# A graph network with two passes over a 5120 x 5120 matrix: small inputs in two transfers, no unread products, another order for the first two panels, and y worked between two halves of a unit's turn

### Which function is being tuned?

```
# x: 5120 x 64, adj: 5120 x 5120, float32
e = [par_u0*par_u1*(diag_u * x_u @ W_u) + x_u ; par_i0*par_i1*(diag_i * x_i @ W_i) + x_i]
h = adj @ (adj.T @ e)                                  # pass 1: y = adj.T @ e, h = adj @ y
x = layernorm(x + layernorm(h)*ln_gamma + ln_beta + x)
u = tanh([x, t] @ W1 + b1) @ W2 + b2
g = adj @ x - rowsum(adj) * x                          # pass 2, then times B.T
x = layernorm(x + u + g @ B.T)
```

### What was edited?

Gamma, beta, par and t are no longer a transfer of their own that is broadcast to 128 partitions; the host lays them out in `columns`, and b2 is laid out for all partitions too. The twelve matmuls whose product nobody reads, twice in panel 0 (`spin`), are gone. The fourth unit (n = 3) now has the split of the first three (VectorE one block, ScalarE eight, GpSimd seven). For the first y, GpSimd places nothing: VectorE places five blocks, ScalarE copies y after three blocks of unit 3 and places its part after five, and unit 4 is turned ahead of y. The rows of panel 2 are loaded ahead of its third made piece. From panel 1 on, the turn of every third unit of a panel is two instructions: the first half ahead of the work on y, the second behind it.

```diff
-SPINS = {0: 6, 4: 6}
+FIRST_BEFORE_YT = 3
+FIRST_BEFORE_Y = 5
-FIRST_UNITS = 3
+FIRST_UNITS = 4
...
-            sp.dma_start(lines_sb[:, :], lines[0:2 * D + 5].partition_broadcast(P)).then_inc(small_loaded, 16)
...
-            for c in MADE:
-                load_piece(0, 2, c)
-            round_of_loads(0, first=2)
+            load_piece(0, 2, MADE[0])
+            load_piece(0, 2, MADE[1])
+            load_rows(0, 2, 0)
+            load_piece(0, 2, MADE[2])
+            round_of_loads(0, first=2, begun=True)
...
-            sp.dma_start(b2_sb, lines[2 * D + 5:3 * D + 5].partition_broadcast(P)).then_inc(b2_loaded, 16)
+            sp.dma_start(b2_sb, b2).then_inc(b2_loaded, 16)
...
 (gpsimd)
-                    if at == POOL_BEFORE_Y and u > 0 and v == (1 if u > 1 else 0):
+                    if at == POOL_BEFORE_Y and u > 1 and v == 1:
                         place_y(u)
...
 (scalar, round_of_copies)
-                            if v == 0:
-                                place(k, n, 0, ACT_BEFORE_Y)
+                            behind = FIRST_BEFORE_YT if v == 0 else 0
+                            until = FIRST_BEFORE_Y if v == 0 else ACT_BEFORE_Y
+                            if behind > 0:
+                                place(k, n, 0, behind)
                             copy_yt(k * SLOTS + u, u + 1)
-                            place(k, n, 0 if v == 1 else ACT_BEFORE_Y, ACT_BEFORE_Y if v == 1 else 2 * ACT_BEFORE_Y)
+                            place(k, n, behind, until)
                             place_y(k * SLOTS + u)
-                            place(k, n, ACT_BEFORE_Y if v == 1 else 2 * ACT_BEFORE_Y, len(ACT_BLOCKS))
+                            place(k, n, until, len(ACT_BLOCKS))
...
 (vector)
+            def turn_first_half(k, n):
+
+                u, v = divmod(n % (SLOTS * MADES), MADES)
+                dve.wait_ge(landed[u][MADE[v]], k * 16 + 16)
+                dve.wait_ge(dve_placed, made_count(k, 0, n) + (1 - MADE_BUFFERS))
+                dve.wait_ge(act_placed, made_count(k, 0, n) + (1 - MADE_BUFFERS))
+                dve.wait_ge(pool_placed, made_count(k, 0, n) + (1 - MADE_BUFFERS))
+                nc.vector.transpose(blocks_of(n)[:, 0:UNIT // 2], panel_unit(u, MADE[v])[:, 0:UNIT // 2])
+
+            def turn_second_half(k, n):
+
+                u, v = divmod(n, MADES)
+                nc.vector.transpose(blocks_of(n)[:, UNIT // 2:], panel_unit(u, MADE[v])[:, UNIT // 2:]
+                                    ).then_inc(blocks_turned, 1)
...
                         place(k, n, 0, DVE_BEFORE_Y)
                         less_last(k * SLOTS + u)
+                        turn_second_half(k, n + 1)
                         place(k, n, DVE_BEFORE_Y, len(DVE_BLOCKS))
                     else:
                         place(k, n, 0, len(DVE_BLOCKS))
-                    if not last or n + MADE_BUFFERS < SLOTS * MADES:
+                    if v == 0 and (u > 0 or not isinstance(k, int) or k > 0):
+                        turn_first_half(k, n + MADE_BUFFERS)
+                    elif not last or n + MADE_BUFFERS < SLOTS * MADES:
                         turn_blocks(k, n + MADE_BUFFERS)
...
+            turn_blocks(0, 4)
             turn_y(1, 0)
-            place_y(1, Y_DVE)
-            turn_blocks(0, 4)
+            place_y(1, Y_DVE + Y_POOL)
             less_last(1)
...
 (tensor, first_of_pair)
-                    spin(SPINS.get(at, 0))
```

More of the change, by code:

```diff
@@ L126, with gnn_kernel @@
 EARLY = 4
-def gnn_kernel(nc, adj, adj_rows, x, matrices, columns, lines, out):
+def gnn_kernel(nc, adj, adj_rows, x, matrices, columns, b2, out):
     with ExitStack() as ctx:
@@ L144, in gnn_kernel @@
         columns_sb = sb("columns_sb", [P, columns.shape[1]])
-        lines_sb = sb("lines_sb", [P, lines.shape[0] - D])
         par_prod = sb("par_prod", [P, 2])
@@ L186, in gnn_kernel @@
         w_ii = matrices_sb[:, P:2 * P]
-        widths = [P, HIDDEN, D, GROUPS * HALVES, 1, 1]
+        widths = [P, HIDDEN, D, GROUPS * HALVES, 1, 1, D, D, 4, 1]
         ends = [sum(widths[:n + 1]) for n in range(len(widths))]
[L190 to L194, removed]
+        bb, w1_sb, w2_sb, diag_sb, w1_t, b1_sb, gamma_sb, beta_sb, par_sb, t_sb = (
+            columns_sb[:, e - w:e] for w, e in zip(widths, ends))
         b2_sb = y_raw[:, 0:D]
@@ L397, in load_piece, with round_of_loads @@
                 load(k * SLOTS + slot, slot, c)
-            def round_of_loads(k, first=0, last=False):
+            def round_of_loads(k, first=0, last=False, begun=False):
                 for u in range(first, SLOTS):
@@ L403, in round_of_loads @@
                         pieces += [(k + (u + 1) // SLOTS, (u + 1) % SLOTS, c) for c in MADE]
-                    load_rows(k, u, 0)
+                    if not begun or u > first:
+                        load_rows(k, u, 0)
                     if last and u == SLOTS - 1:
@@ L485, in place_y @@
                 pool.wait_ge(y_turned, done)
-                if done > 1:
-                    pool.wait_ge(y_ready, done - 1)
+                pool.wait_ge(y_ready, done - 1)
                 for d, j in Y_POOL:
@@ L654, in _ @@
             nc.vector.memset(eps_sb[:, :], EPS).then_inc(constants_ready, 1)
-            dve.wait_ge(small_loaded, 3 * 16)
+            dve.wait_ge(small_loaded, 2 * 16)
             nc.vector.tensor_tensor(par_prod[:, 0:2], par_sb[:, 0:4:2], par_sb[:, 1:4:2],
@@ L735, in less_last @@
                 dve.wait_ge(act_placed_y, done)
-                dve.wait_ge(pool_placed_y, min(done, PANELS - 1) if isinstance(done, int) else done)
+                if not isinstance(done, int) or done > 1:
+                    dve.wait_ge(pool_placed_y, (min(done, PANELS - 1) if isinstance(done, int) else done) - 1)
                 if not isinstance(done, int) or done > 1:
@@ L901, in _ @@
                 turn_chunk(acc[:, c, :], x_front, c, x_turned)
-            pe.wait_ge(small_loaded, 3 * 16)
+            pe.wait_ge(small_loaded, 2 * 16)
             for c in range(CHUNKS):
@@ L916, in first_product @@
                 return last
-            def spin(times):
-                for _ in range(times):
-                    pe.matmul(bank_y[:, 2 * P:4 * P], ident[:, :], columns_sb[:, 0:2 * P], start=True, stop=True)
             def first_of_pair(k, u, at):
@@ L1143 @@
             .transpose(3, 1, 2, 0).reshape(P, GROUPS * HALVES),
-            w1[D].reshape(P, 1), np.asarray(L1_gnn_b1).reshape(P, 1)], axis=1),
-        "lines": np.concatenate([L0_gnn_ln_gamma, L0_gnn_ln_beta, L0_gnn_par_u, L0_gnn_par_i, L1_gnn_t, L1_gnn_b2]),
+            w1[D].reshape(P, 1), np.asarray(L1_gnn_b1).reshape(P, 1),
+            np.tile(np.concatenate([L0_gnn_ln_gamma, L0_gnn_ln_beta, L0_gnn_par_u, L0_gnn_par_i, L1_gnn_t]), (P, 1))],
+            axis=1),
+        "b2": np.tile(np.asarray(L1_gnn_b2), (P, 1)),
     }
```

### What does the profiler show before the change?

The page is one execution under the profiler, slowest core; times in us unless marked ns, Lnnn a source line. Parts: engine busy times, 40 slices in busy tenths (PEclk is TensorE's granted clock), DMA queues, the critical chain, the costliest instruction groups (busy, mean ns, idle before and its releaser), DMA issues. The chain is left out here.

```text
span 588.8 us, 10147 instructions
## 1 busy us (share of the span) xinstructions
PE 562.1 (95%) x3406; PEld 255.6 (43%) x3406; DVE 388.7 (66%) x767; ACT 274.0 (47%) x498; POOL 303.7 (52%) x529
## 2 busy tenths in 40 slices
PE   5869999999999999999999999999999999999995
PEld 5644454544554544454444444333333333333341
DVE  2998788899888899888889787378851120001234
ACT  3974776666786666777666675211112200000010
POOL 0975776667786667777667677200004783000031
PEclk9989899999999999999999999999999999999999
DMA  7999999999999999999999986779999999999994
GB/s 304 424 422 420 420 421 421 420 420 420 421 421 424 421 422 422 420 423 422 421 423 418 422 358 267 287 286 424 419 422 421 420 421 421 421 421 421 421 421 174
DMA packets 33442, 235.49 MB, mean 400 GB/s; under 512 B 3840, under 2 KB 4224, under 8 KB 4992
## 3 DMA queue, kind: packets, MB, share of 16 engines
q1 hardware_dynamic: 33408, 235.05, 96.5%
HBM read 233.73 MB, written 1.31 MB: 399 GB/s over the span
## 5 line engine op out<-in xcount | busy, mean ns | idle before, releaser
L501 POOL COPY scratch<-scratch 32x512 f32<-32x512 f32 x363 | 237.4, 654 | 86.6 <-PE bank_v L913 27.6
L569 ACT COPY scratch<-scratch 32x512 f32<-32x512 f32 x366 | 225.5, 616 | 17.6 <-DVE scratch L694 11.5
L954 PE MATMUL acc<-ring,y_sb 128*64 128x512 f32 x800 | 200.4, 598 | 4.2 <-DVE y_sb L739 3.8
L996 PE MATMUL acc<-ring,scratch 128*64 128x512 f32 x768 | 169.6, 594 | 0.5 <-DMA ring<-in_adj 0.3
L694 DVE STREAM_TRANSPOSE scratch<-ring 128x2048 f32<-128x2048 f32 x60 | 138.7, 2312 | 29.8 <-DMA ring<-in_adj 25.9
L707 DVE COPY scratch<-scratch 32x512 f32<-32x512 f32 x231 | 138.1, 598 | 3.4
L913 PE MATMUL bank_a<-scratch,e_ht 128*64 128x256 f32 x800 | 101.3, 382 | 3.3 <-POOL scratch L501 3.3
L913 PE MATMUL bank_v<-scratch,e_ht 128*64 128x256 f32 x800 | 100.2, 382 | 3.4 <-DMA scratch<-in_adj_rows 1.9
L996 PEld LDWEIGHTS acc<-ring,scratch 128*64 128x64 f32 x768 | 53.7, 137 | 108.0 <-issue 105.1
L913 PEld LDWEIGHTS bank_a<-scratch,e_ht 128*64 128x64 f32 x800 | 58.7, 138 | 66.2 <-issue 45.6
L913 PEld LDWEIGHTS bank_v<-scratch,e_ht 128*64 128x64 f32 x800 | 58.5, 138 | 63.9 <-issue 42.8
(11 more groups left out here) (81 smaller groups left out, 226.9 us busy)
## 6 DMA issues: line engine op xcount, KB each, us to landing
ring<-in_adj SPq DMA_DIRECT2D x176, 1024.0 KB, 13.9
scratch<-in_adj_rows SPq DMA_DIRECT2D x40, 1024.0 KB, 9.1
scratch<-in_adj SPq DMA_DIRECT2D x4, 1024.0 KB, 6.6
ring<-in_x SPq DMA_DIRECT2D x1, 1280.0 KB, 5.5
out_rows<-e_ht SPq DMA_DIRECT2D x5, 256.0 KB, 7.3
scratch<-in_x SPq DMA_DIRECT2D x1, 1024.0 KB, 4.8
scratch<-in_x SPq DMA_DIRECT2D x1, 256.0 KB, 2.6
columns_sb<-in_columns SPq DMA_DIRECT2D x1, 181.0 KB, 5.5
```

The costliest lines, as they stand in the source:

```text
L501: last = nc.gpsimd.tensor_copy(quadrant_column(made_unit(n), r, q), quadrant_column(blocks_of(n), q, r))
L569: last = nc.scalar.copy(quadrant_column(made_unit(n), r, q), quadrant_column(blocks_of(n), q, r))
L954: last = pe.matmul(acc[h * D:(h + 1) * D, c, :], y_sb[:, f * D:(f + 1) * D], piece(u, c, f, h), start=first and f == 0, stop=False, skip_g ...
L996: last = pe.matmul(acc[h * D:(h + 1) * D, c, :], weights[:, f * D:(f + 1) * D], early_piece(c, f, h) if early else piece(u, c, f, h), star ...
```

### How long did it take before?

| | us |
|---|---|
| median of 3 runs | 590.98 (590.35 to 591.88) |
| profiled execution, its own time | 590.62 |
| its span | 588.8 |
| busy: PE / DVE / ACT / POOL | 562.1 / 388.7 / 274.0 / 303.7 |
| DMA | 235.49 MB, mean 400 GB/s |

### Did it help?

About level: a run takes 0.32% less time than it did.

| | us |
|---|---|
| before, median of 8 runs | 590.93 (590.16 to 591.88) |
| after, median of 8 runs | 589.07 (588.07 to 589.78) |
| ratio | 0.9968, 95% interval 0.9959 to 0.9977 |
| span of the profiled execution | 588.8 before, 586.9 after |

The change is 590.93 - 589.07 = 1.86 us faster.

The account below looks back on a forecast made before the run. It took pass 1 as bound by DMA and TensorE, nearly level, with TensorE later at its end. Terms of 1.1 + 1.1 + 1.1 + 0.9 = 4.2 us were cut to about 3 by DMA's limit: 588.0 us, range 585.8 to 590.6.

Parts of the forecast that it names:

- An earlier start of the matrix stream: Start of pass 1: DMA engines left unused between 6 and 8 us by the broadcast transfer; filling this gives about 1.1 us.
- small packets: Start, 6 to 8 us: the cause given for the 1.1 us of unused DMA engines, in the broadcast transfer.
- The new order of panels 0 and 1: Panels 0 and 1: TensorE's 3.31 us wait for GpSimd's blocks of unit 3 should shrink by about 1.1 us.
- y between the halves: Pass 1: half of a 2.31 us turn leaves y's path; waits of 2.20 and 0.98 shrink by 1.1 and 0.9.
- TensorE is the later one at the end of pass 1: End of pass 1: DMA share falls to 0.81, so TensorE's earlier start should reach there; the unchanged rest moves with it.
- the sum: Whole kernel: 1.1 + 1.1 + 1.1 + 0.9 = 4.2 us, of which about 3 us was taken as likeliest.
- a bound for this: Pass 1: saturated DMA can give only its own 1.1 us and the 0.95 us idle at the end.
- the clock fell as feared: Panel 0, strongest way to lose: lower clock, first y some 4 us later, 592.5 us; chance of slower 0.08.

### Why was the prediction right in its direction, and where its sum was wrong?

The main cause of the measured gain is the broadcast transfer of the small inputs. It was fourth in the DMA queue at the start, ahead of the matrix, and read one source for all 128 partitions. From 5.5 to 8.5 us the DMA share was 0.54, and the first piece of the matrix could be turned at 11.67 us; in the changed kernel the share is 1.02 and the first turn starts at 9.94 us. The windows view, first of before, then of after:

```profile
5.50:8.50 3.00, 2.16 (x10) 2.17 (x11) 0.00 (x0) 0.75 (x2) 0.00 (x0) 1.00 0.54 175
```

```profile
5.50:8.50 3.00, 2.13 (x10) 2.13 (x11) 0.87 (x5) 0.71 (x2) 0.00 (x0) 1.00 1.02 415
```

Taken out alone, with all else as before, it made the kernel 588.77 instead of 590.82 us (ratio 0.9967), as much as the whole change (0.9968). Put back alone, it brought the changed kernel to 591.46 us (1.0006).

Where the rest of the change went shows in one profiled execution of each kernel. All positions are in us from the start of the span; "landing" means that a piece of the matrix has arrived.

| kernel | last turn of pass 1 that waits for a landing | last subtraction of pass 1 | first load of pass 2 issued | end of TensorE's last wait for a landing | median time |
|---|---|---|---|---|---|
| before | 345.00 | 374.00 | 385.81 | 571.28 | 590.93 |
| changed, broadcast transfers put back | 345.25 | 373.58 | 385.39 | 570.94 | 591.46 |
| before, with the small inputs in two transfers | 343.31 | 372.17 | 383.99 | 569.68 | 588.77 |
| before, small inputs laid out in a third transfer | 343.14 | 372.02 | 383.83 | 570.16 | 589.07 |
| changed, each turn in one instruction | 343.40 | 372.27 | 384.08 | 570.14 | 589.16 |
| changed | 343.25 | 371.57 | 383.39 | 569.38 | 589.07 |
| changed, unread matmuls put back | 343.07 | 371.39 | 383.21 | 570.02 | 588.38 |
| changed, old order of the first two panels | 343.19 | 371.52 | 383.33 | 568.82 | 588.17 |

Up to the last landing of pass 1 that VectorE waits for, only the broadcast matters: with it that turn starts at 345.00 to 345.25 us, without it at 343.07 to 343.40, whatever the order, the halves and the unread matmuls are. From there to the end of pass 1 it takes 28.3 us in the four kernels with the halves and 28.9 to 29.0 in the four without. From there to the first load of pass 2 it takes 11.8 us in all eight. From that load to the last landing that TensorE waits for it takes 185.5 to 186.8 us, a spread of 1.3 us that goes with no part of the change.

- **An earlier start of the matrix stream, forecast at 1.1 us: right in mechanism, too small in size.** The forecast took the idle share of two whole microseconds. The gap was longer, 3 x (1 - 0.54) = 1.4 us from 5.5 to 8.5, and one transfer fewer went with another 0.25 us. The first turn moved by 1.73 us, and with this part alone the kernel was 2.05 us faster.
- **The cause given to it, small packets: the right transfer, the wrong cause.** The same 66.5 KB, laid out by the host and in as many packets, landed in 5.4 instead of 7.0 us and gave 589.07 us. What held the queue up was mainly the source that is repeated, not the size of the transfer or of its packets.
- **The new order of panels 0 and 1, forecast at 1.1 us: wrong.** TensorE's wait for unit 3 fell from 3.31 to 2.59 us, but 0.61 of these 0.72 us only mean that TensorE came to the wait later, and it resumed panel 1 only 0.1 us earlier than the start's own shift of 1.73 us gives. In the three kernels with the new order whose granted clock was 1.00 from 25 to 30 us it resumed 0.6 to 0.8 us earlier than that, but next to nothing reached the end of pass 1: with the old order back the last subtraction started at 371.52 instead of 371.57 us and the kernel took 588.17 us (ratio 0.9963 against 0.9968). Moving GpSimd's part of y to VectorE, with unit 4 turned ahead of it, even made the first y later: five copies of 32x64 took 3.21 us while GpSimd placed blocks, and the old order had y ready 1.8 us sooner (36.93 against 35.12 us, ends of the subtraction).
- **y between the halves, forecast at 1.1 us in panel 1 and 0.9 us late in pass 1: the early gain is lost, most of the late one is kept.** Against the changed kernel with each turn in one instruction, the wait for y in panel 1 was 1.64 instead of 3.02 us, but VectorE then waited longer for the pieces to land: 27.4 us in all from 65 to 335 us, against 20.8. At the end of pass 1 the wait of 0.97 us for y near 340 us is gone, one of 0.31 us for a made block has come, and pass 1 ended 0.70 us sooner. This gain shows in the trace up to the first load of pass 2 and not in the medians (589.16 us with turns in one instruction, 589.07 with halves).
- **"TensorE is the later one at the end of pass 1", and the rest moves with it: it holds in the traces, with 0.5 us lost in pass 2.** The last subtraction of pass 1 started 2.43 us earlier than before, of which 1.75 is there at the last landing that VectorE waits for and 0.68 comes behind it, and the first load of pass 2 was issued 2.42 us earlier. In pass 2 the DMA share is 1.00 to 1.02 from 390 to 575 us and the last matmuls wait for landings; that stretch was 0.5 us longer than before, within its spread over the eight kernels.
- **The step that failed is the sum.** The order's 1.1 us and the halves' 1.1 us in panel 1 were added to the 0.9 us at the end, as if a wait shortened early in pass 1 came off the time. VectorE waited for a landing in every panel even before the change (16 waits, 20.3 us, from 65 to 335 us), and such leads end in a longer wait of that kind. At the end of pass 1 nothing of the two terms is left that the traces could show. The forecast had a bound for this, since it said that DMA can give only 1.1 and 0.95 us; that is 2.05 us, near the measured 1.86, and it took about 3 all the same, without a reason.
- **The unread matmuls: the clock fell as feared, the time did not rise by 4 us.** In the changed kernel the granted clock was 0.66 from 25 to 30 us, and 0.50 to 0.51, that is 1.2 instead of 2.4 GHz, from 26 to 29, after TensorE had been idle for 3.16 us; 48 first products took 7.30 us. It isn't sure to fall: in the kernel with each turn in one instruction, which lacks the unread matmuls too, it was 1.00 in that stretch, and TensorE resumed panel 1 0.45 us sooner. At the end of pass 1 only 0.2 us of this is left, and with the matmuls put back the kernel took 588.38 us, which the intervals don't tell from the change.

So the range held the time, and the forecast of 588.0 was 1.1 us too low, but a good part of that nearness is luck: the stream's term was 0.6 us too small, and the engine terms, 1.1, 1.1 and 0.9 us, were too large by 2.4 of 3.1 us. What stays open is what the halves are worth in the time. The three kernels with halves and without the broadcast have medians of 588.17 to 589.07 us, the three without either 588.77 to 589.16, which agrees with the 0.5 us of the traces and does not prove it; with the broadcast the changed kernel was 0.64 us slower than the kernel before. The intervals reach 0.5 to 0.8 us to either side of each median, so whether the order and the absent matmuls are worth some tenths isn't settled either.

### What carries over to other kernels?

Where a kernel streams one large input with its DMA engines busy nearly from start to end, a good place to look for time is what stands in the queue ahead of that input; here one 66.5 KB transfer with a repeated source held up the start of a 591 us kernel by 1.5 us, and laying it out was worth 0.3% at the end. Savings on engines that merely keep pace with the stream turn into longer waits for it. So before adding them up, look in the list of waits for the last place in the stage where an engine waits for a landing: here what was saved ahead of it was lost, and what was saved behind it was kept in part, 0.5 to 0.7 us. A wait that got shorter is no gain by itself either; look at when the engine goes on. Undo the parts of a change one by one, since three of the four here, each with a visible local effect, did not show in the time.

### What did the runs show of the hardware that was not expected?

A small transfer can hold up the large ones behind it in its queue by more than its bytes: 66.5 KB are 0.16 us at 420 GB/s (an estimate from the rate of the stream here), and the DMA engines lost 1.4 us with a source that is repeated over the partitions, and not with the same bytes laid out.

The same instructions can meet a different clock. The changed kernel and the one with each turn in one instruction have the same program up to 45 us, and yet they had granted clocks of 0.66 and 1.00 from 25 to 30 us. TensorE had been idle just before for 3.16 us in the first and 2.67 in the second.

VectorE's copies of 32x64 took 604 to 650 ns each while GpSimd copied blocks of 32x512 (607 ns on average), and 5 of them took 0.99 us with GpSimd at rest:

```profile
370.30 0.99 DVE L743 COPY y_raw<-yt_sb 32x64 f32<-32x64 f32 x5
```

Their length beside GpSimd is that of a GpSimd copy. By the Trainium skill, "SBUF — State Buffer", section "SBUF: two separate sides", VectorE (in its 2-port modes) and GpSimd share a port pair that one instruction holds as an exclusive lock to its end. The trace fits this, with 3.21 us for five copies against 0.99, though no row shows in which mode VectorE ran. So moving small copies from GpSimd to VectorE while GpSimd works on is not the saving that their length in a quiet stretch suggests.
